# Two head groups packed into one block turn for a full-row output projection, and value products issued by pairs of steps

### Which function is being tuned?

```python
def _attention(x, W_q, W_k, W_v, W_o):          # b=4, l=512, dm=256, 16 heads of 16
    q, k, v = split(x @ W_q.T), split(x @ W_k.T), split(x @ W_v.T)
    attn = softmax(scale * einsum('bnqd,bnkd->bnqk', q, k), axis=-1)
    o = einsum('bnqk,bnkd->bnqd', attn, v)
    return o.transpose(0, 2, 1, 3).reshape(b, l, dm) @ W_o.T
...
x = x + relu(x @ Wd_b.T + bd) @ Wu_b.T + bu      # adapter, weights per sequence
x = x + a_alpha * _attention(_ada_rmsnorm(x, t, ...), W_q, W_k, W_v, W_o)
return x + f_alpha * _swiglu(_ada_rmsnorm(x, t, ...), gate_w, hidden_w, out_w, out_b)
```

### What was edited?

The value products of two steps are issued together at every second step, with four probability buffers (the fourth lies behind the two-part output buffer) and three score banks. A group's result is turned by VectorE in blocks of 32 by 32 straight from PSUM; in that form its sums are columns, and the reciprocal and the scaling are done there. Two groups are written side by side into one buffer (`un`), turned back once, split, and multiplied with `wo` in full rows of 128 (reordered once in the prologue, without padding). The transposes by TensorE, the copies of `u` and the spread of the reciprocals fall away. The feed-forward's output moves from PSUM banks 6 and 7 to 3 and 7. `LEAD`, the number of row maxima taken ahead of the attention, goes from 30 to 34, and the stages in `IN_ATT` and `MID` are placed anew.

```diff
-        wo = place("wo", [P, 2, G, D], F32R)
+        wo = place("wo", [P, 2, DC, D], F32R)
...
-        NPR = 3
+        NPR = 4
...
-        rden = place("rden", [P, NT, 4])
-        rden_rows = place("rden_rows", [P, NT, 4, 32])
+        rden = place("rden", [P, L // 32])
+        ut = place("ut", [P, L // 32, 32])
+        un = place("un", [P, L // 32, 32])
...
+        FFN_BANK = (3, 7)
...
-        LEAD, UNITS, STEPS = 30, 4, 4 * G
+        LEAD, UNITS, STEPS = 34, 4, 4 * G
...
-        FIRST_SOME = (2, 1, 1)
+        FIRST_SOME = (2, 2, 1, 1, 1)
...
-                  13: ["squares"], 15: ["sum"], 16: ["rroot"], 18: ["rows"], 19: ["scale"], 20: ["affine"], 21: ["split"],
-                  23: ["q"], 24: ["qsplit"], 25: ["k"], 27: ["ksplit"]}
-        for g, halves in enumerate(((8, 9, 10, 12, 14), (16, 17, 18, 19, 20), (24, 25, 26, 27, 28))):
-            for h, name in zip(halves, ("ucopy", "den", "recip", "rec", "oscale")):
-                at = IN_ATT.setdefault(h, [])
-                at.insert(1 if at == ["squares"] else 0, f"{name}{g}")
-        MID = ["bank_left", "ucopy3", "outp0", "den3", "recip3", "outp1", "rec3", "oscale3", "outp2", "outp3", "va0", "va1",
-               "xtwo", "vcopy0", "back_sum", "va2", "va3", "back_rows", "vcopy1", "back_low", "before0", "gate0", "before1",
-               "hid0", "before2"]
+                  13: ["squares"], 15: ["sum"], 16: ["rroot"], 17: ["rows"], 18: ["scale", "affine"], 19: ["split"],
+                  21: ["q"], 22: ["qsplit"], 23: ["k"], 25: ["ksplit"]}
+        for g in range(G - 1):
+            IN_ATT.setdefault(8 * g + 8, []).insert(0, f"uturn{g}")
+            IN_ATT.setdefault(8 * g + 9, []).insert(0, f"unorm{g}")
+        MID = ["bank_left", "uturn3", "outp0", "unorm3", "va0", "va1", "va2", "va3", "outp1", "vcopy0", "vcopy1", "xtwo", "before0",
+               "back_sum", "before1", "back_rows", "before2", "back_low", "gate0", "before3", "hid0", "before4"]
...
# TensorE
-                    if t >= 2:
-                        pe.wait_ge(exp_done, 64 * b + t - 1)
-                    pe.matmul(ps[:, 4 + t % 2, :], kst[0:KALL, 4 * g + j, kt * P:(kt + 1) * P], qst[0:KALL, 4 * g + j, :],
+                    if t >= 3:
+                        pe.wait_ge(exp_done, 64 * b + t - 2)
+                    pe.matmul(ps[:, 4 + t % 3, :], kst[0:KALL, 4 * g + j, kt * P:(kt + 1) * P], qst[0:KALL, 4 * g + j, :],
...
-                def s_den(b, g):
-
-                    pe.wait_ge(u_copied, G * b + g + 1)
-                    if g >= 1:
-                        pe.wait_ge(o_scaled, G * b + g)
-                    for t in range(NT):
-                        mm = pe.transpose(ps[:, 6, t * P:(t + 1) * P], u[:, t * P:(t + 1) * P], ident[:])
-                    mm.then_inc(den_ready, 1)
-
-                def s_rec(b, g):
-
-                    pe.wait_ge(rden_spread, G * b + g + 1)
-                    for t in range(NT):
-                        mm = pe.transpose(ps[:, 6, t * P:(t + 1) * P], rden_rows[:, t, :, :].rearrange("p j r -> p (j r)"), ident[:])
-                    mm.then_inc(rec_ready, 1)
...
+                def s_outp(b, c):
+                    pe.wait_ge(o_hi, DC * b + c + 1)
                     for m in range(DC):
                         for pw in range(2):
-                            pe.matmul(ps[:, 2 + m, :], wo[:, pw, g, m * P:(m + 1) * P], os_[:, 0, g, :],
-                                      start=(g == 0 and pw == 0), stop=False)
-                    pe.wait_ge(o_lo, G * b + g + 1)
+                            pe.matmul(ps[:, 2 + m, :], wo[:, pw, c, m * P:(m + 1) * P], os_[:, 0, c, :],
+                                      start=(c == 0 and pw == 0), stop=False)
+                    pe.wait_ge(o_lo, DC * b + c + 1)
                     for m in range(DC):
-                        mm = pe.matmul(ps[:, 2 + m, :], wo[:, 0, g, m * P:(m + 1) * P], os_[:, 1, g, :],
-                                       start=False, stop=False)
+                        mm = pe.matmul(ps[:, 2 + m, :], wo[:, 0, c, m * P:(m + 1) * P], os_[:, 1, c, :],
+                                       start=False, stop=(c == DC - 1))
...
-                        if j == 1 and s >= 1:
+                        if j == 1 and s >= 2 and s % 2 == 0:
+                            values(b, s - 2)
+                            values(b, s - 1)
+                        if j == 1 and s == STEPS - 1:
                             values(b, s - 1)
...
# VectorE
+                def s_uturn(b, g):
+
+                    dve.wait_ge(pv_done, STEPS * b + 4 * g + 4)
+                    if g % 2:
+                        dve.wait_ge(u_scaled, G * b + g)
+                    nc.vector.transpose(ut[:].rearrange("p n c -> p (n c)"), ps[:, 7, :]).then_inc(u_turned, 1)
+
+                def s_unorm(b, g):
+                    n, c = G * b + g, g // 2
+                    dve.wait_ge(u_turned, n + 1)
+                    nc.vector.reciprocal(rden[:], ut[:, :, DH]).then_inc(rden_ready, 1)
+                    dve.wait_ge(rden_ready, n + 1)
+                    nc.vector.tensor_tensor(un[:, :, DH * (g % 2):DH * (g % 2) + DH], ut[:, :, 0:DH],
+                                            rden[:].unsqueeze(2).broadcast_to([P, L // 32, DH]), ALU.mult).then_inc(u_scaled, 1)
+                    if g % 2 == 0:
+                        return
+
+                    dve.wait_ge(u_scaled, n + 1)
+                    if c == 1:
+                        dve.wait_ge(o_lo, DC * b + 1)
+                    nc.vector.transpose(u[:], un[:].rearrange("p n c -> p (n c)")).then_inc(u_back, 1)
+                    dve.wait_ge(u_back, DC * b + c + 1)
+                    nc.vector.tensor_copy(os_[:, 0, c, :], u[:]).then_inc(o_hi, 1)
...
```

More of the change, by code:

```diff
@@ L90, in adapter_block_kernel @@
         wa = place("wa", [P, 2, 512], F32R)
-        NPR = 3
+        NPR = 4
         probs_at = end_of[0]
-        probs = place("probs", [P, NPR, 4, L])
+        probs = place("probs", [P, NPR - 1, 4, L])
         staged_at = end_of[0]
@@ L116, in adapter_block_kernel @@
         os_at = end_of[0]
-        os_ = place("os_", [P, 2, G, L], F32R)
+        os_ = place("os_", [P, 2, DC, L], F32R)
+        probs_last = place("probs_last", [P, 4, L], at=os_at + 8192)
+        end_of[0] = os_at + 16384
         act = place("act", [P, 2, L], at=os_at)
         acts = place("acts", [P, 2, 2, L], F32R, at=os_at + 4096)
-        onat = place("onat", [P, NT, D], at=os_at + 12288)
+        onat = place("onat", [P, NT, D], at=os_at)
         ys = place("ys", [P, 2, DC, L], F32R, at=probs_at)
@@ L136, in adapter_block_kernel @@
         qkvo_in = place("qkvo_in", [P, 4, DC, D])
-        wo_pad = place("wo_pad", [P, DC, G, 4, 32])
+        wo_turned = place("wo_turned", [P, DC, DC, 4, 2, DH])
         ddT = place("ddT", [P, 2, 4, 512])
@@ L150, in adapter_block_kernel @@
         groups = ["cond0", "cond1", "condm", "base", "v"]
-        late = ["q", "k", "o0", "o1"] + [f"{w}{k}{half}" for w in "gh" for k in range(DC) for half in range(2)]
+        late = ["q", "k", "o"] + [f"{w}{k}{half}" for w in "gh" for k in range(DC) for half in range(2)]
         late += [f"w{p}" for p in range(FC // 2)]
@@ L188, in blocks_of @@
             if g[0] == "o":
-                return [(wo_pad[:, m, 2 * int(g[1]) + i, :, :].rearrange("p j r -> p (j r)"), i * D + m * P)
-                        for i in range(2) for m in range(DC)]
+                return [(wo_turned[:, m, i].rearrange("p j q d -> p (j q d)"), i * D + m * P) for i in range(DC) for m in range(DC)]
             if g[0] in "gh":
@@ L201, in kept_at @@
                 return wqk[:, "qk".index(g), part, :, :].rearrange("p k n -> p (k n)")
-            if g[0] == "o":
-                i = 2 * int(g[1])
-                return wo[:, part, i:i + 2, :].rearrange("p g n -> p (g n)")
+            if g == "o":
+                return wo[:, part].rearrange("p i n -> p (i n)")
             if g[0] in "gh":
@@ L239, in adapter_block_kernel @@
         score_ready, exp_done, pv_done = sem("score_ready"), sem("exp_done"), sem("pv_done")
-        rden_spread = sem("rden_spread")
-        u_copied, den_ready, rden_ready, rec_ready, o_scaled, o_hi, o_lo = (
-            sem("u_copied"), sem("den_ready"), sem("rden_ready"), sem("rec_ready"), sem("o_scaled"), sem("o_hi"), sem("o_lo"))
+        u_turned, rden_ready, u_scaled, u_back, o_hi, o_lo = (
+            sem("u_turned"), sem("rden_ready"), sem("u_scaled"), sem("u_back"), sem("o_hi"), sem("o_lo"))
         wo_ready, x2_ready, x2_sq, x2_sum = sem("wo_ready"), sem("x2_ready"), sem("x2_sq"), sem("x2_sum")
@@ L291, in adapter_block_kernel @@
         IN_ATT = {4: ["moved", "xT"], 5: ["xcopy"], 6: ["xsplit"], 8: ["down"], 9: ["relu"], 11: ["up"], 12: ["resid"],
[L292 to L300 removed]
+                  13: ["squares"], 15: ["sum"], 16: ["rroot"], 17: ["rows"], 18: ["scale", "affine"], 19: ["split"],
[5 more added lines that the diff above has]
```

(66 more changed lines are left out.)

15 lines of the change are left out of this document (removed).

### Where does the old version spend its time?

One profiled execution on the slowest core, in us unless ns is written; L12 is line 12 of the kernel. 1 busy time (PEld: TensorE's weight loads), 2 busy tenths in 40 slices (PEclk: granted clock), 3 DMA queues, 4 the chain that ended last, 5 costly groups with the idle time before them and its releaser, 6 DMA issues.

```text
span 611.6 us, 8331 instructions
## 1 busy us (share of the span) xinstructions
PE 538.2 (88%) x2715; PEld 302.5 (49%) x2715; DVE 365.2 (60%) x645; ACT 250.1 (41%) x440; POOL 133.5 (22%) x120
## 2 busy tenths in 40 slices
PE   4999358378999889999999899999899999988896
PEld 4666246211344467733346576334366753224684
DVE  2444238286785667777864677776737777822322
ACT  1546340312664341265752311756513137672311
POOL 1211340440222012232311123224011220010231
PEclk9999767565999999999999899999998999999799
DMA  9996344920002950010139200100490001000001
GB/s 324 382 375 235 80 163 154 243 69 1 1 9 89 260 109 2 1 36 1 52 112 257 43 0 1 35 1 1 168 238 5 1 0 35 2 0 1 0 1 34
DMA packets 43015, 53.81 MB, mean 88 GB/s; under 512 B 5809, under 2 KB 40369, under 8 KB 40945
## 3 DMA queue, kind: packets, MB, share of 16 engines
q1 hardware_dynamic: 42416, 52.74, 29.0%
q0 software_dynamic: 576, 0.79, 0.6%
HBM read 37.62 MB, written 15.73 MB: 87 GB/s over the span
## 4 chain that ended last, share of the span: by engine, by line
PE 73%; DVE 11%; DMA 5%; issue 4%; ACT 3%; SPq 2%; POOL 1%; DVEq 0%; POOLq 0%; ACTq 0%
PE ps L668 10%; PE ps L643 10%; PE ps L742 9%; PE ps L658 8%; PE ps L747 5%; PE ps L492 5%; PE ps L724 4%; DVE negmax L1020 3%; PE ps L503 3%; PE ps L728 2%; ACT probs L841 2%; PE ps L702 2%; PE ps L624 2%; PE ps L713 1%; PE ps L678 1%
## 5 line engine op out<-in xcount | busy, mean ns | idle before, releaser
L1020 DVE TENSOR_REDUCE negmax<-ps 128x1 f32<-128x512 f32 x256 | 163.2, 684 | 59.7 <-PE ps L643 58.1
L841 ACT ACTIVATE probs<-ps 128x512 f32<-128x512 f32 x256 | 140.3, 597 | 108.8 <-PE ps L658 107.8
L643 PE MATMUL ps<-kst,qst 96*128 96x512 bf16 x256 | 98.4, 413 | 15.7 <-DMA kst<-qk_scr 9.2
L658 PE MATMUL ps<-qst,kst 98*128 98x512 bf16 x256 | 92.4, 391 | 7.0 <-ACT probs L841 4.6
L668 PE MATMUL ps<-probs,vaug 128*32 128x512 f32 x512 | 69.1, 612 | 3.8 <-ACT probs L841 3.8
L1207 POOL TENSOR_TENSOR acts<-act,acts 128x512 fp32r<-128x512 f32 x32 | 41.1, 1286 | 128.4 <-DVE acts L1096 128.4
L854 ACT ACTIVATE sg<-ps 128x512 f32<-128x512 f32 x32 | 19.1, 598 | 111.7 <-PE ps L747 111.7
L658 PEld LDWEIGHTS ps<-qst,kst 98*128 98x128 bf16 x256 | 23.4, 98 | 80.9 <-ACT probs L841 65.6
L643 PEld LDWEIGHTS ps<-kst,qst 96*128 96x128 bf16 x256 | 22.5, 100 | 61.5 <-DVE negmax L1020 36.5
L742 PE MATMUL ps<-ys,gw 128*128 128x512 f32 x128 | 40.4, 436 | 6.0 <-ACT ys L833 6.0
L1094 DVE TENSOR_TENSOR act<-ps,sg 128x512 f32<-128x512 f32 x32 | 22.1, 692 | 36.4 <-PE ps L747 36.4
(11 more groups left out here) (154 smaller groups left out, 706.8 us busy)
## 6 DMA issues: line engine op xcount, KB each, us to landing
dd_in<-in_L_cond_Wdd SPq DMA_DIRECT2D x8, 1024.0 KB, 7.3
dd_in<-in_L_cond_Wdu SPq DMA_DIRECT2D x8, 1024.0 KB, 7.2
qst<-qk_scr SPq DMA_DIRECT2D x8, 768.0 KB, 8.2
kst<-qk_scr SPq DMA_DIRECT2D x8, 768.0 KB, 10.2
qk_scr<-qs SPq DMA_DIRECT2D x8, 384.0 KB, 2.6
qk_scr<-ks SPq DMA_DIRECT2D x8, 384.0 KB, 2.6
xnat<-in_x SPq DMA_DIRECT2D x4, 512.0 KB, 5.7
qk_scr<-qs SPq DMA_DIRECT2D x8, 256.0 KB, 2.9
```

The source lines that it names most:

```text
L643: pe.matmul(ps[:, bank, :], qst[0:KMAX, h, t * P:(t + 1) * P], kst[0:KMAX, h, :], start=True, stop=True).then_inc(max_ready, 1)
L658: pe.matmul(ps[:, 4 + t % 2, :], kst[0:KALL, 4 * g + j, kt * P:(kt + 1) * P], qst[0:KALL, 4 * g + j, :], start=True, stop=True).then_inc(s ...
L841: nc.scalar.activation(probs[:, s % NPR, j, :], ps[:, 4 + t % 2, :], ACT.Exp, scale=SCALE).then_inc(exp_done, 1)
L1020: nc.vector.tensor_reduce(negmax[:, h, t:t + 1], ps[:, bank, :], AX_X, ALU.max, negate=True).then_inc(max_read, 1)
```

### What were the times without the change?

| | us |
|---|---|
| median of 3 runs (lowest, highest) | 612.66 (611.47, 614.11) |
| the profiled execution: its time, its span | 613.37, 611.6 |
| TensorE matmul busy | 538.2 (88%) |
| VectorE busy | 365.2 (60%) |
| ScalarE busy | 250.1 (41%) |
| GpSimd busy | 133.5 (22%) |
| mean granted TensorE clock | 0.935 |

### What was predicted before the run?

TensorE was taken to bound the loop. Net 8 us a turn, 32 us for four, plus about 1 us in the prologue, less a tenth for waits on ScalarE, gave 583 us, 80% range 572 to 597.

### What happened to the run time?

Run time went up by 2.5%.

| | before | after |
|---|---|---|
| median, us | 612.07 (610.82 to 614.11, 4 runs) | 628.08 (625.69 to 630.22, 4 runs) |
| ratio, 95% interval | | 1.0247 (1.0208 to 1.0286) |
| profiled execution, its span | 613.37, 611.6 | 626.81, 625.0 |
| TensorE matmul busy | 538.2 (88%) | 524.4 (84%) |
| mean granted TensorE clock | 0.935 | 0.896 |

The account below looks back on a forecast made before the run.

Parts of the forecast that it names:

- Half as many value blocks save 1.6 us a turn: Attention: value products in 8 blocks instead of 16, each saving the dearer score behind and change over ahead; 1.6 us.
- a lower clock as the way to the slower side: Feed-forward's start: dear VectorE turns and idle gaps lower the clock, losing 2 us a turn, 620 us; slower given 0.06.
- the 0.69 assumed: Attention: a VectorE turn of a group from PSUM was taken to cost as much as a PSUM copy, 0.69 us.
- The third score bank and the fourth probability buffer gain 1 us.: Attention: they let ScalarE run on while the doubled value block holds TensorE; 1 us a turn.
- TensorE work that disappears shortens a turn almost one for one: Attention and the stretch before feed-forward: TensorE bounds both, VectorE and ScalarE are behind; net 8 us a turn.
- 6.8 us for transposes and output projection: Per turn: two sets of transposes per head group go, some 4 us; output projection falls to 12 matmuls, 2.8 us.
- only 1 us back for the cover that this stretch loses: Between attention and feed-forward: squares and row statistics lose the value projection as cover; 1 us a turn taken back.
- About 1 us less in the prologue: Prologue, ahead of the first attention: about 1 us saved once, beside the 32 us for four turns.

### Why was the prediction wrong?

The forecast was 583 us, 5% less; measured were 628 us, 2.5% more; a slower kernel had been given a chance of 0.06. The main cause is the issue of the value products in pairs. Put back to single steps, with all else of the change kept, the kernel took 610.3 us, 17.8 us less; and the pairs alone, put into the old kernel, made it 629.7 us, 2.8% slower.

- **"Half as many value blocks save 1.6 us a turn": the failed step, with the wrong sign.** The price of changing between score and value products was real and small: a score behind a block took 0.32 us instead of 0.22, and 16 products in one block 1.90 us instead of 2.00. (The Trainium skill, "TensorEngine Tiling (Array Packing)", section "Key Properties", says that switching the tiling mode drains TensorE; those 0.10 us agree in direction, and no run isolated the drain.) What was not priced is what stands behind TensorE. It feeds ScalarE (exponentials, 0.60 us each) and VectorE (row maxima, 0.68 us each) from two or three PSUM banks. During 1.9 us of value products they get nothing new: in the old kernel with pairs alone ScalarE stood idle 2.23 us around one such block, against 1.37 us around a single one at the same place, and then TensorE waited for it to free the banks, 3.5 us in the second turn's attention against 0.9 us without pairs. In that attention the pairs cost 4.0 us in the new kernel and 4.7 us in the old.
- **Part of that price is the clock.** In the new kernel's second attention single steps took 2.2 us of idle time and 1.8 us of busy time away, and the granted clock rose from a mean of 0.97 to 1.00; in the old kernel the pairs had added 3.2 us of idle and 1.6 us of busy time. In the first attention of the changed kernel the clock fell behind a slack spell: after 1.55 busy of 3 us it ran at 0.51, half of full speed, for 7 us, and 16 value products took 3.64 us. Another slack spell, 1.05 busy of 2 us, was followed by the full clock. (The Trainium skill, "TensorE: Matmul & The Clock Gate", section "Part 1: The HAM clock gate": "the default state is throttled, and activity releases the throttle"; the trace agrees in that the clock was full again after TensorE had been busy all of 4 us at a mean of 0.57.) The forecast named a lower clock as the way to the slower side, but laid it to dear VectorE turns and to the feed-forward's start; the turns took 0.72 us, near the 0.69 assumed.
- **"The third score bank and the fourth probability buffer gain 1 us."** They did not make up for the longer block, but the traces show what they may have done. With pairs TensorE waited for ScalarE ahead of scores 1.2 us in the new kernel's second attention (1.0 us with single steps), against 3.5 us in the old kernel. What it waited for longer there was VectorE's row maxima, whose two banks the change left as they were: 2.2 us with pairs, 1.0 us with single steps. In the last turn's attention the pairs cost 6.1 us in the old kernel and 0.95 us in the new. What the bank and the buffer give by themselves was not tried.
- **"TensorE work that disappears shortens a turn almost one for one": too simple.** The work did go: with single steps TensorE is busy 24.4 us less in all, 6.1 us a turn, where the forecast had 6.8 us for transposes and output projection. But the second attention has 4.4 us less TensorE work than the old one (51.33 against 55.77) and is only 2.5 us shorter; the rest became idle time (5.3 against 3.4 us). The new wait is not for ScalarE or VectorE, which take 3.2 us together in both kernels, but 1.4 us for GpSimd's row statistics of the next sequence, a stage that the change placed earlier. Between attention and feed-forward TensorE is busy 2.6 us less (10.72 against 13.31 us) and the stretch takes 14.95 instead of 14.75 us. There a chain through four engines (VectorE's turns, last projection, squares, root, norm) sets the end, as read from the trace, and TensorE's clock is lower (0.88 against 1.00). The forecast had taken only 1 us back for the cover that this stretch loses. Restoring the old order there, on top of single steps, gained nothing: 613.2 us.
- **"About 1 us less in the prologue": wrong sign.** One item of padded weights fell away, so every later item moved up in a fixed list of stages, and the transposes of the gate weights came ahead of the down projection. TensorE stood 14.6 us for their load with the down projection ready, and the first row maxima started at 120.6 us instead of 117.6. With single steps, putting the transposes behind again gave 5.1 us: 605.1 us, 1.4% faster than the old kernel. With pairs the same repair gave about 1 us, no more than the spread of the runs, although the first row maxima then started 2.8 us earlier; in the one trace the second attention ran at a mean clock of 0.90 and took 65.0 us instead of 60.6.

With the pairs and the new order in the prologue both undone the rest of the change is worth 1.4%; the larger gain that was forecast for it is not there. Where it went is accounted for above by stretches of single traces; what takes it in the attention is read from them and was not tested by a run of its own. (The forecast's terms a turn, 4, 2.8, 1.6 and 1 less 1 us, add up to 8.4; it went on with 8, which is no part of the miss.)

### What carries over to other kernels?

When one engine feeds two others through a few banks, the length of a block that feeds neither is a cost of its own: compare it with the time that the consumers need to drain those banks before merging blocks to save changeovers. When an item is dropped from a list of stages that several engines walk in order, look at which transfer each later item now waits for, and what stands behind it. Work removed from the busiest engine counts only where that engine, and not a chain through others, sets the end of the stretch.

### What did the runs show of the hardware?

The turn of a 128x512 block in 32 by 32 pieces, read from PSUM by VectorE, took 0.716 us, hardly more than the plain copy (0.692 us). The granted clock of TensorE fell to half inside attentions with pairs: the first ran at a mean of 0.88 (53.90 of 61.01 us busy), with 7 us at 0.51. How much of an attention ran so differed between executions with the same instructions: that first attention took 61.01 us at a mean clock of 0.88 in one trace and 57.48 us at 0.95 in another. The second attention, with the same code behind another order in the prologue, took 65.0 us at 0.90 instead of 60.6 us at 0.97; its busy time grew by 4.8 us (57.9 against 53.1) and its idle time did not, so the 4.4 us came from the clock or nearly so. A stretch at a lower mean clock was not always the longer one: the second feed-forward took 45.48 us at a mean clock of 0.97 with single steps, 47.32 us at 1.00 with the row maxima moved into it.
